# GpSimd's row scatters of batch 0 regrouped, and the loads of compact expert results moved into GpSimd's own queue

## The diff under test

`load_c` is taken out of SyncE's program. Its waits and its two loads now stand at the head of `put_c(m)`, on GpSimd, right in front of the wait for those loads. The four buffers stay. In the routing of batch 0, 19 steps of the sort instead of 12 stand in group 5 of round 8 and 5 instead of 7 in group 6; the 5 steps of group 7 are gone from there. ScalarE's part of the sort is one group earlier. Of the 32 scatters of batch 0, 3 instead of 8 stand ahead of the last tile's first norm, 5 and 4 in the next two groups, as before, and 20 instead of 15 in the last group.

```diff
@@ SyncE
-            def load_c(m):
-
-                sp_.wait_ge(s_cst, 32 * (m + SLIP + 1))
-                if m == 0:
-                    sp_.wait_ge(s_pev, TC)
-                if m >= 4:
-                    sp_.wait_ge(s_ysc[m % 4], 16 * CH * (m // 4))
-                sp_.dma_start(yc[m % 4], yc_d[BLK * m:BLK * (m + 1), :].rearrange("(p c) q -> p c q", c=CH)).then_inc(s_yc[m % 4], 16)
-                sp_.dma_start(dc[m % 4][:], dc_d[BLK * m:BLK * (m + 1), :].rearrange("(p c) q -> p (c q)", c=CH)).then_inc(s_yc[m % 4], 16)
-
...
-                if n >= NBK + SLIP + 4:
-                    load_c(n - NBK - SLIP - 4)
                 if n - 4 in SUM_AT:
                     store(SUM_AT[n - 4])
             for n in range(last - 3, last):
                 store_c(n)
-                if n == last - 3:
-                    load_c(n - 1 - NBK - SLIP)
-                if n < last:
-                    load_c(n - NBK - SLIP)
@@ ScalarE
-                if (i, g) == (NT, 6):
+                if (i, g) == (NT, 5):
                     sorter_act(act, 0)
@@ VectorE
-                for _ in range({(NT, 0): 1, (NT, 1): 4, (NT, 2): 6, (NT, 3): 6, (NT, 5): 12, (NT, 6): 7, (NT, 7): 5, (NT + 1, 2): 5, (NT + 1, 3): 3}.get((i, g), 0)):
+                for _ in range({(NT, 0): 1, (NT, 1): 4, (NT, 2): 6, (NT, 3): 6, (NT, 5): 19, (NT, 6): 5, (NT + 1, 2): 5, (NT + 1, 3): 3}.get((i, g), 0)):
@@ GpSimd
             def put_c(m):
 
+                pool.wait_ge(s_cst, 32 * (m + SLIP + 1))
+                if m == 0:
+                    pool.wait_ge(s_pev, TC)
+                if m >= 4:
+                    pool.wait_ge(s_ysc[m % 4], 16 * CH * (m // 4))
+                L.dma_start(yc[m % 4], yc_d[BLK * m:BLK * (m + 1), :].rearrange("(p c) q -> p c q", c=CH)).then_inc(s_yc[m % 4], 16)
+                L.dma_start(dc[m % 4][:], dc_d[BLK * m:BLK * (m + 1), :].rearrange("(p c) q -> p (c q)", c=CH)).then_inc(s_yc[m % 4], 16)
                 pool.wait_ge(s_yc[m % 4], 32 * (m // 4 + 1))
                 for c in range(CH):
...
-                at = {(NT, 7): (0, 8), (NT + 1, 1): (8, 13), (NT + 1, 3): (13, 17), (NT + 1, 6): (17, 32)}.get((i, g))
+                at = {(NT, 7): (0, 3), (NT + 1, 1): (3, 8), (NT + 1, 3): (8, 12), (NT + 1, 6): (12, 32)}.get((i, g))
```

## The program it belongs to

```python
x = layernorm(x + mamba2_mixer(x))        # 2 batches x 2048 tokens x 128
x = layernorm(x + adapter_moe(x))         # top-2 of 8 experts, bottleneck 64
x = layernorm(x + linear_attention(x))    # no softmax: x (Wq, sum of x^T x)
# last layer: top-2 of 8 experts, hidden 512
out = zeros_like(x_flat)
for e in range(8):
    w_e = sum(where(expert_indices == e, expert_weights, 0), -1)
    h = relu(x_flat @ w1[e].T + b1[e])
    out += w_e[:, None] * (h @ w2[e].T + b2[e])
x = layernorm(x + out)
```

## Where the time went without the edit

| what | value |
|---|---|
| time, median of 3 | 649.37 us (644.84 to 651.16) |
| profiled execution: time, span | 654.42 us, 652.7 us |
| TensorE busy | 509.4 us (78%) |
| VectorE busy | 417.5 us (64%) |
| ScalarE busy | 370.5 us (57%) |
| GpSimd (POOL) busy | 296.8 us (45%) |
| chain that ended last: TensorE, VectorE, GpSimd, ScalarE, DMA | 47%, 14%, 13%, 8%, 8% |

### Its profile

One profiled execution on the slowest core, in us unless ns is written; L12 is line 12 of the kernel. 1 busy time (PEld: TensorE's weight loads), 2 busy tenths in 40 slices (PEclk: granted clock), 3 DMA queues, 4 the chain that ended last, 5 costly groups with the idle time before them and its releaser, 6 DMA issues.

```text
span 652.7 us, 9115 instructions
## 1 busy us (share of the span) xinstructions
PE 509.4 (78%) x2615; PEld 407.5 (62%) x2615; DVE 417.5 (64%) x1183; ACT 370.5 (57%) x736; POOL 296.8 (45%) x366
## 2 busy tenths in 40 slices
PE   4775779898989898988567598899998988978300
PEld 2654567777777777877445476677886766766200
DVE  4829788888878787387432258867675667654214
ACT  4244646656666564345130455888887777976204
POOL 0223644353635443244776103877203784125745
PEclk9566988979888989669686799999999998989755
DMA  7033516060506050040111444588776898897532
GB/s 244 24 117 105 186 34 212 10 212 9 195 10 210 11 192 28 4 146 1 41 42 54 156 149 141 196 258 293 255 257 226 223 259 232 213 233 218 161 122 104
DMA packets 37632, 94.41 MB, mean 145 GB/s; under 512 B 9984, under 2 KB 10464, under 8 KB 36208
## 3 DMA queue, kind: packets, MB, share of 16 engines
q1 hardware_dynamic: 33488, 85.31, 41.8%
q0 software_dynamic: 4096, 8.53, 4.2%
HBM read 67.93 MB, written 32.95 MB: 155 GB/s over the span
## 4 chain that ended last, share of the span: by engine, by line
PE 47%; DVE 14%; POOL 13%; issue 8%; ACT 8%; DMA 8%; SPq 1%; DVEq 0%; ACTq 0%; POOLq 0%
PE ps L982 5%; PE ps L422 5%; PE ps L424 4%; PE ps L423 4%; DMA stage<-w_split 3%; PE ps L920 3%; PE ps L888 3%; POOL xs L1908 3%; POOL x_sorted L1889 2%; ACT x L637 2%; PE ps L1120 2%; PE ps L909 2%; POOL y_back L1896 2%; PE ps L1117 2%; DVE acc L1443 2%
## 5 line engine op out<-in xcount | busy, mean ns | idle before, releaser
L1889 POOL DMA_INDIRECT x_sorted<-x,pos x64 | 63.6, 993 | 21.4 <-issue 18.5
L1693 DVE TENSOR_TENSOR x_lo<-acc,x_hi 128x512 fp32r<-128x512 f32 x60 | 41.1, 687 | 45.3 <-ACT x_hi L1350 45.3
L422 PE MATMUL ps<-wst,stage 128*128 128x512 f32 x120 | 51.8, 432 | 13.6 <-DMA stage<-w_split 13.6
L1443 DVE SCALAR_TENSOR_TENSOR acc<-raw,convw_sb,acc 128x512 f32<-128x512 f32 x72 | 58.1, 809 | 6.5 <-ACT raw L1216 5.2
L637 ACT ACTIVATE x<-x,shiftln,rstdln 128x128 f32<-128x128 f32 x80 | 32.9, 488 | 36.7 <-POOL shiftln L631 36.7
L424 PE MATMUL ps<-wst,stage 128*128 128x512 f32 x120 | 48.6, 405 | 0.0
L423 PE MATMUL ps<-wst,stage 128*128 128x512 f32 x120 | 48.6, 405 | 0.0
L982 PE MATMUL ps<-Wu_sb,h 128*128 128x128 f32 x256 | 44.3, 326 | 2.7 <-DVE h L1557 2.7
L1346 ACT ACTIVATE acc<-ps,bsel 128x512 f32<-128x512 f32 x60 | 42.2, 703 | 6.9 <-PE ps L424 6.9
L982 PEld LDWEIGHTS ps<-Wu_sb,h 128*128 128x128 f32 x256 | 39.0, 231 | 7.0 <-DVE h L1557 3.5
L1896 POOL DMA_INDIRECT y_back<-xT_sb,dc x32 | 31.4, 982 | 25.4 <-DMA dc<-y_where 17.2
(11 more groups left out here) (282 smaller groups left out, 1548.4 us busy)
## 6 DMA issues: line engine op xcount, KB each, us to landing
stage<-w_split SPq DMA_DIRECT2D x60, 512.0 KB, 5.0
w_split<-wst SPq DMA_DIRECT2D x8, 1024.0 KB, 10.3
xg<-x_sorted SPq DMA_DIRECT2D x30, 264.0 KB, 4.2
x_sorted<-in_pad SPq DMA_DIRECT2D x6, 1056.0 KB, 8.5
rows<-decay_rows SPq DMA_DIRECT2D x8, 512.0 KB, 5.4
y_compact<-z SPq DMA_DIRECT2D x11, 256.0 KB
y_back<-z SPq DMA_DIRECT2D x9, 256.0 KB, 2.3
wraw<-in_w1T SPq DMA_DIRECT2D x8, 256.0 KB, 9.2
```

Of the source, the lines that this page charges most:

```text
L422: pe.matmul(dst, a_hi, b_hi, start=start, stop=False)
L1443: s_tap.inc(V.scalar_tensor_tensor(out=a, in0=raw[:, i, k:k + TILE], scalar=convw_sb[:, i, k:k + 1], in1=a, op0=ALU.mult, op1=ALU.add))
L1693: V.tensor_tensor(h1_lo[i], h1[i], h1_hi[i].bitcast(F32), ALU.subtract).then_inc(s_hlo, 1)
L1889: L.indirect_dma_start(xs_d[b][:, :], bass.IndirectOffsetOnAxis(ap=pos[b][:, k, c:c + 1], axis=0), x3[b][:, c, :], None).then_inc(s_scat, 16)
```

## Timing with the edit

Change in run time: +4.2%.

| | before | after |
|---|---|---|
| time, median of 6 | 649.94 us (644.84 to 655.79) | 677.01 us (675.19 to 679.57) |
| ratio | | 1.0419, 95% interval 1.0385 to 1.0452 |
| profiled execution: time, span | 654.42 us, 652.7 us | 675.19 us, 673.0 us |

The kernel became 27 us slower. The two spans differ by only 20.3 us, since the profiled execution of before, at 654.42 us, lies at the upper end of its kernel's times.

The account below looks back on a forecast made before the run. The prediction took GpSimd's scatters to bound the kernel's end. From 649.4 us it added 22 for loads no longer prefetched, took off 3 for the front and 1 for quicker loads: 667 us, range 656 to 679.

Parts of the forecast that it names:

- what bounds the end: At the end, from 608.82 to 628.8 us, only GpSimd's scatters bound the kernel; about 24 us of other work follow.
- that prefetch is lost: Compact results' loads at the end: each piece issues, waits, scatters in series, 9.9 us; eight cost 79 us, 22 us later.
- strongest case for a faster kernel: End: GpSimd's loads land in about 1 us, a piece costs 6.4 us, kernel 643 us; faster by over 1%: 0.07.
- The step that failed: Routing of batch 0: five fewer scatters bring the last tile's first norm forward by up to 6.3 us; 3 us gained.
- the sign of the front: Routing of batch 0 with the last tile's norms: claimed faster, 3 us gained.
- the size of the loads' part: Loads and scatters at the end: issued by 651 instead of 628.8 us, 22 us later, all on the path.
- the microsecond taken off for quicker loads: End of the kernel: 1 us taken off the sum for quicker loads once the weights' transfers have ended.

Follow-up runs that it names:

- front part alone: Kernel before with only the earlier sort steps, ScalarE's part one group earlier and scatters in groups of 3, 5, 4 and 20: 650.92 us, ratio 1.003.

## Looking back

### Why the kernel became slower

**Main cause: the loads of the compact results are no longer ahead of the scatters.** In the old kernel SyncE loaded a piece while GpSimd scattered the one before. In the new one GpSimd issues two loads, waits for them and only then issues four scatters, and this series of eight pieces sets the end. Moving the loads alone cost 24.6 us (ratio 1.038, interval 1.0316 to 1.0444) of the 27 us. With the loads still on GpSimd, but one piece ahead, the loss was 6.7 us (ratio 1.0104, interval 1.0059 to 1.0148). So about 18 us are load latency that nothing covers. Reading the traces from the end of the last norm of batch 0 to the start of the last scatter, as differences of the rows:

| kernel | from, to us | length us |
|---|---|---|
| before, the profiled execution | 571.97, 627.80 | 55.8 |
| scatters of batch 0 regrouped alone, loads on SyncE | 570.91, 622.17 | 51.3 |
| front part alone, loads on SyncE | 568.75, 619.90 | 51.2 |
| loads on GpSimd, one piece ahead | 568.71, 627.74 | 59.0 |
| loads on GpSimd alone | 574.20, 649.81 | 75.6 |
| the whole change | 573.54, 646.47 | 72.9 |

Against the 51.3 us of a kernel with SyncE's loads, this stretch is 21.6 us longer with the whole change and 24.3 us longer with the loads alone. The run with one piece ahead takes 7.7 us more: its first scatter comes 9.4 us behind the norm instead of 5.2, since GpSimd waits there 4.8 us for the store of the second piece, and the scatters then take 49.6 us instead of 46.1, with two issues of loads in front of six of the later pieces. These are of the size of its remaining 6.7 us; neither was taken away in a run of its own.

The end behind the last scatter is longer too. From its start to the end of the span it took 24.7 to 25.0 us in the three kernels with SyncE's loads and 26.3 to 26.5 us in the three with GpSimd's. Most of this is the last wait of the trace, of SyncE for TensorE's sequencer, here before and then after (in total, count, longest):
```profile
SPq L171 <- PEq L171: 1.5, 1, 1.5
```
```profile
SPq L171 <- PEq L171: 2.8, 1, 2.8
```
The runs do not show why it grows. With it the traces put the price of the moved loads at 23 to 26 us, around the 24.6 us of the times.

A piece after the change, in the quiet last part, is 1.15 us for issuing two loads, a 2.2 us wait and the scatters, 8.2 us together. The second load's landing ends the wait. The time of a GpSimd row of 0.57 us is not that of the load: it landed 2.6 us after its issue. The Trainium skill, page "Perfetto Trace Analysis", section "DMA Instruction — SWDGE (GPSIMD)", says the same of such rows: their end is the end of descriptor generation and not of the transfer. A smaller load would hardly shorten the wait, as far as the trace tells: 2 KB took 2.6 us and 256 KB, issued right in front of it, 2.8 us. No run made the loads smaller. The page "DMA: Bandwidth & Descriptors" of the Trainium skill, section "Anatomy of one DMA — SWDGE (gpsimd) path", gives a fixed part of about 2 us that is mostly completion; for 256 KB its fit comes to an estimate of 2.6 us, and the trace's 2.8 us agrees. For 2 KB the fit comes to an estimate of 2.0 us, and the trace has 2.6 us, with the larger load issued right in front.

**Right: what bounds the end, and that prefetch is lost.** The prediction said that GpSimd's scatters set the end, that the series can start no earlier since a norm stands in front of it (after the change the first load was issued at 573.81, 0.27 us behind that norm), and that each piece would cost issuing, landing and scattering in series. It put this at 22 us; the run with this part alone gave 24.6 us. Two sizes in it missed in opposite directions. A piece was put at 9.9 us and took 9.2 us on average (73.6 us for eight, from 573.81 to 647.42): issuing the first load took 0.6 us and not 1.2, and in the last four pieces the scatters started 2.8 us behind the start of the second issue and not 3.6. On the other side the series of before was read from one long execution of 654.42 us, in which scatters waited more for loads: 55.8 us, against 51.2 and 51.3 us in the two runs whose tail is the same program. The difference of the two kernels was then put on top of the median, 649.4 us. That 22 us came so near the measured price is in part luck, as these two errors of some 5 us each cancelled. Its strongest case for a faster kernel, GpSimd's loads landing in about 1 us, did not come about: they took 2.8 and 2.6 us.

**Wrong: the front was put at 3 us faster and is 2 to 3 us slower.** The front is the routing of batch 0 with the last tile's norms. The step that failed said that five fewer scatters in front of the last tile's norm bring it forward by up to 6.3 us, which was counted as 3 us gained. It held for the scatters alone: regrouped without the sort, the norm came 14.7 us behind the norm before it instead of 20.2, when its statistics were ready, and the stretch from the norm before it to the last tile's transposes for the last layer took 62.6 us against 64.3 us before. But the sort steps moved with them. ScalarE's part of the sort now stands in front of its work for the last tiles, and ScalarE runs in order. Before, timeline of ScalarE, then of TensorE (two views of the same kernel):
```profile
303.45 1.38 ACT L1280 ACTIVATE h<-ps,bd_sb 128x512 f32<-128x512 f32 x2 [0.83 <-PE ps L424]
304.73 1.64 ACT L637 ACTIVATE x<-x,shiftln,rstdln 128x128 f32<-128x128 f32 x4
306.35 0.22 ACT L819 ACTIVATE rbe<-rbd 128x16 f32<-128x16 f32 x1
```
```profile
308.70 2.05 PE L920 MATMUL ps<-Wout_sb,z 128*128 128x128 f32 x16 [0.74 <-POOL z L1842]
```
After, ScalarE and then TensorE:
```profile
307.01 0.22 ACT L803 ACTIVATE rbe<-rbd 128x16 f32<-128x16 f32 x1 [3.75 <-DVE rbd L70]
307.34 0.31 ACT L805 ACTIVATE rbgz<-rbgz 128x128 f32<-128x128 f32 x1
307.56 1.25 ACT L1264 ACTIVATE h<-ps,bd_sb 128x512 f32<-128x512 f32 x2
308.69 1.64 ACT L621 ACTIVATE x<-x,shiftln,rstdln 128x128 f32<-128x128 f32 x4
```
```profile
310.39 1.12 PE L981 MATMUL ps<-const_sb,x 128*128 128x128 f32 x4 [5.63 <-ACT x L621]
311.30 1.92 PE L984 MATMUL ps<-x 128*128 128x128 f32 x8
313.00 3.22 PE L904 MATMUL ps<-Wout_sb,z 128*128 128x128 f32 x16
```
ScalarE waits 3.75 us for VectorE's sort (rbd) and does the last two hidden activations of a tile at 307.56 instead of 303.45, and the norm's activation of x behind them at 308.69 instead of 304.73. TensorE waits for that x: it idles 5.63 us, and the output projection of the last tile starts at 313.0 instead of 308.7 and takes 3.22 us instead of 2.05. VectorE's own work for the tile is late as well, by a smaller amount: it makes xs behind the sort steps, and GpSimd's product z, which the projection also needs, starts 2.3 us later. Timeline of GpSimd, before and then after:
```profile
307.38 1.26 POOL L1842 TENSOR_TENSOR z<-xs,z 128x512 f32<-128x512 f32 x1 [3.60 <-DVE xs L1519]
```
```profile
309.64 1.27 POOL L1826 TENSOR_TENSOR z<-xs,z 128x512 f32<-128x512 f32 x1 [5.20 <-DVE xs L1503]
```
This z ends at 310.91, 2.1 us before the projection starts, so ScalarE's delay is the one that counts. (The whole trace of the change is 0.7 us later here, from the norm in front on: 301.38 against 300.71.) Counted from that norm, the statistics come 4.8 us later than with the scatters regrouped alone: 3.6 us are the later start of the projection's 16 matmuls, 1.2 us their longer time. So the norm's statistics are ready only at 320.9 us, which is where the norm had stood before, behind eight scatters. GpSimd was idle for 6.07 us in front of it; with the twenty scatters of its last group still to come it ended them at 362.5 us, and these held the second norm until 362.55.

The stretch is bounded by these rows, here of before, in the timelines of GpSimd and TensorE:
```profile
300.71 0.24 POOL L626 TENSOR_SCALAR rstdln<-mvln 128x4 f32<-128x4 f32 x1 [0.93 <-DVE mvln L610]
```
```profile
364.96 1.11 PE L1006 MATMUL ps<-const_sb,x 128*128 128x128 f32 x4 [0.38 <-DVE G L1577]
```
It took 64.3 us in before and 64.2 us in the run with only the loads moved, 67.5 us with the front part alone, 67.2 us with the whole change (301.38 to 368.58), 62.6 us with the scatters regrouped alone; the run with the loads one piece ahead, whose front is that of before, took 65.5. So executions whose front is the same differ by up to 1.3 us here, the front part costs 2 to 3 us in the traces, and the earlier sort, by the difference to the run with the scatters regrouped alone, 4.6 to 4.9 us. The times agree with that but do not prove it: front part alone 1.003 (0.9989 to 1.0071), regrouped alone 0.9995 (0.9956 to 1.0034).

**The sum.** 649.4 + 22 - 3 - 1 = 667 us was forecast, within the range 656 to 679 which held the 677.0 us. Of the 10 us between, 5 to 6 are the sign of the front, 2 to 3 the size of the loads' part, with the longer end behind the last scatter in it, and 1 the microsecond taken off for quicker loads. All three lay to the same side, and the time came out near the upper end of the range.

### What to carry to other kernels

A load moved into the queue of the engine that consumes it needs its own place in that engine's order: issued right in front of its wait, it adds its whole latency to each turn, and four buffers do nothing. One turn of look-ahead got back about 18 of 24.6 us here, though the issues themselves and a wait for a piece not yet needed remained as costs of the in-order engine. When small steps of one engine's plan are moved earlier to free another, look at every third engine that hands over between them: here ScalarE's two small activations of 0.22 and 0.31 us, which waited for VectorE, held two longer ones by 4 us.

### What the runs showed of the hardware that was not expected

Issuing a plain load on GpSimd is cheap: 0.57 us a row, for 256 KB and for 2 KB alike, against 0.96 us and a 0.3 us pause for an indirect transfer of 128 rows. Issued and waited for one piece at a time, GpSimd's loads of 256 KB landed earlier than SyncE's had (2.9 us against 3.6 us, medians of all eight from 560 us on). With the loads one piece ahead, among the scatters, they took 3.8 us. So the difference is not that of the queues alone.

TensorE's granted clock was 0.50 of full speed from 309 to 315 us after the change and 1.00 in the same stretch before: the lower and the upper of its two levels, 1.2 and 2.4 GHz. It was 1.00 up to 308 us and fell behind that, while TensorE idled from 304.76 to 310.39, 5.63 us; in the old kernel's trace the idle time here was 2.31 us, up to 306.41, and the clock stayed at 1.00. With the front part alone TensorE idled for 5.63 us up to 303.76, and the clock was 0.50 from 303 to 309 us. The same 16 matmuls took 3.22 us instead of 2.05, so part of the front's loss is the lower clock. Windows of both kernels, before and then after (stretch, its length, busy time of PE, PEld, DVE, ACT, POOL with counts, granted clock, DMA share, GB/s):
```profile
309.00:315.00 6.00, 3.91 (x24) 2.52 (x22) 3.73 (x17) 0.59 (x1) 3.37 (x4) 1.00 0.07 23
```
```profile
309.00:315.00 6.00, 4.61 (x22) 4.62 (x23) 2.10 (x9) 2.03 (x6) 4.41 (x4) 0.50 0.08 25
```
